# Layer-norm statistics of a vision tower, made by ScalarE and GpSimd instead of VectorE

**Profile.** How to read it: one execution, slowest core, us unless ns; L and a number is a source line. 1 busy time by engine, 2 the same in 40 slices (tenths; PEclk the granted TensorE clock), 3 DMA queues, 4 the chain that set the end, 5 groups by cost and what they waited for, 6 DMA issues and landing times.

```text
span 5104.9 us, 109972 instructions
## 1 busy us (share of the span) xinstructions
PE 4706.4 (92%) x28684; PEld 3948.8 (77%) x28684; DVE 4858.5 (95%) x25009; ACT 3031.7 (59%) x8460; POOL 2894.8 (57%) x4758
## 2 busy tenths in 40 slices
PE   5899999999999999999999999999999999999995
PEld 4787887787887787787778777778777877878873
DVE  2899999999999999999999999999999999999996
ACT  2466566566566566566566566566565565665653
POOL 2555655655655655655655655555556556555553
PEclk8999999999999999999999999999999999999996
DMA  3121121111111112112112112112111211211110
GB/s 80 24 31 24 27 29 22 27 26 27 27 26 27 27 23 30 27 23 30 27 23 30 27 23 31 27 23 30 27 23 29 29 23 27 31 22 27 26 18 3
DMA packets 322794, 137.80 MB, mean 27 GB/s; under 512 B 222382, under 2 KB 321620, under 8 KB 321876
## 3 DMA queue, kind: packets, MB, share of 16 engines
q1 hardware_dynamic: 322100, 129.80, 17.5%
HBM read 81.53 MB, written 9.63 MB: 18 GB/s over the span
## 4 chain that ended last, share of the span: by engine, by line
DVE 70%; PE 14%; issue 8%; POOL 5%; ACT 2%; SPq 0%; DVEq 0%; DMA 0%; POOLq 0%; ACTq 0%
DVE sc L1206 34%; DVE m L1201 30%; PE TOKB L352 4%; DVE z L1227 3%; PE PROJ L385 1%; PE PROJ L405 1%; PE S L436 1%; PE AVB L463 1%; PE PTB L448 1%; DVE mn L1227 1%; PE S L431 1%; DVE bn L1148 1%; POOL z L1015 1%; POOL rv L1012 1%; DVE bn L1162 1%
## 5 line engine op out<-in xcount | busy, mean ns | idle before, releaser
L1206 DVE MATCH_REPLACE8 sc<-m,sc 128x196 f32<-128x196 f32 (+1 forms) x7296 | 2436.9, 337 | 0.0
L1201 DVE MAX8 m<-sc 128x8 f32<-128x196 f32 (+1 forms) x7296 | 2205.1, 341 | 123.9 <-issue 76.7
L1005 POOL TENSOR_TENSOR xs<-xs,se 128x392 f32<-128x392 f32 x576 | 586.5, 1018 | 1076.9 <-ACT xs L735 1076.9
L742 ACT ACTIVATE z<-z,mn 128x196 f32<-128x196 f32 (+1 forms) x1216 | 546.5, 455 | 410.1 <-DVE mn L1227 407.3
L352 PE MATMUL TOKB<-w_tok,x_side 128*98 128x193 f32 x3072 | 673.9, 373 | 0.0
L1012 POOL TENSOR_TENSOR rv<-rs,mone 128x2 f32<-128x2 f32 (+1 forms) x640 | 447.5, 699 | 398.1 <-ACT z L742 397.9
L352 PEld LDWEIGHTS TOKB<-w_tok,x_side 128*98 128x98 f32 x3072 | 649.5, 307 | 4.3
L1015 POOL TENSOR_SCALAR z<-z,rv 128x196 f32<-128x196 f32 (+1 forms) x1216 | 564.0, 475 | 63.6
L385 PE MATMUL PROJ<-xnT,w_qkv 96*128 96x196 f32 x3072 | 595.0, 346 | 0.8 <-ACT xnT L705 0.6
L352 PE MATMUL TOKB<-w_tok,xw 128*98 128x193 f32 x3072 | 563.1, 337 | 29.5 <-DVE w_tok L1128 20.0
L436 PE MATMUL S<-kT,qz 128*128 128x196 f32 x2304 | 570.8, 349 | 0.0
(11 more groups left out here) (164 smaller groups left out, 7855.5 us busy)
## 6 DMA issues: line engine op xcount, KB each, us to landing
xw<-in_x SPq DMA_DIRECT2D x384, 182.0 KB
qz<-qT SPq DMA_DIRECT2D x768, 48.0 KB, 2.1
out_tokens<-o SPq DMA_DIRECT2D x64, 147.0 KB
xw<-in_x SPq DMA_DIRECT2D x384, 7.0 KB
w_tok<-in_wcorner SPq DMA_DIRECT2D x1, 2304.0 KB
ql<-qT SPq DMA_DIRECT2D x128, 6.0 KB, 1.9
w_qkv<-in_wqkv SPq DMA_DIRECT2D x1, 1728.0 KB
xq<-in_wcenter SPq DMA_DIRECT2D x1, 1152.0 KB
```

Source lines behind the costliest of these rows:

```text
L742: last = A(z[i][0:rows, j, :], z[i][0:rows, j, :], ACT.Exp, bias=mn[i][0:rows, j:j + 1], scale=-1.0, accum_out=rs[i][0:rows, j:j + 1])
L1005: ins = P.tensor_tensor(t[:], t[:], m_, ALU.add)
L1201: V.max(top[0:rows, t, :], t_sc[0:rows, j, :]).then_inc(steps, 1)
L1206: V.match_replace(out=t_sc[0:rows, j, :], in_to_replace=top[0:rows, t, :], in_values=t_sc[0:rows, j, :], imm_value=-BIG).then_inc(steps, 1)
```

**Timings so far.**

| | before |
|---|---|
| time, median of 3 runs | 5102.94 us |
| lowest and highest | 5099.24 and 5117.29 us |
| span of the profiled execution, its own time | 5104.9 us |
| PE (TensorE matmul) busy | 4706.4 us (92%) |
| DVE (VectorE) busy | 4858.5 us (95%) |
| ACT (ScalarE) busy | 3031.7 us (59%) |
| POOL (GpSimd) busy | 2894.8 us (57%) |
| chain of work that ended last | DVE 70%, PE 14%, issue 8%, POOL 5%, ACT 2% |

**Task.**

```python
def _layernorm(x, axis=-1, eps=1e-05):
    m = jnp.mean(x, axis=axis, keepdims=True)
    v = jnp.var(x, axis=axis, keepdims=True)
    return (x - m) / jnp.sqrt(v + eps)
...
    # attention, x: (64, 196, 192)
    dots = jnp.einsum('bhid,bhjd->bhij', q, k) * scale[None, :, None, None]
    se = dots.mean(axis=1, keepdims=True)
    dots = jnp.where(diag, neg_inf, dots)
    _, idx = jax.lax.top_k(dots, int(n * 0.75))
    keep = jnp.zeros((b, h, n, n), dtype=bool).at[bi, hi, ii, idx].set(True)
    attn = jax.nn.softmax(jnp.where(keep, dots, neg_inf) + se, axis=-1)
...
    # mixture of experts: l2_normalize(x) = x / (|x| + 1e-6)
    Xn = l2_normalize(X, axis=-1)
    logits = jnp.einsum('bmd,dnp->bmnp', Xn, sp)
    D = jax.nn.softmax(logits, axis=1)
    C = jax.nn.softmax(logits.reshape(b, m, n * p), axis=2).reshape(b, m, n, p)
    X_tilde = jnp.einsum('bmd,bmnp->bnpd', Xn, D)
    H = gelu(jnp.einsum('bnpd,ndh->bnph', X_tilde, W_down) + b_down)
    Y = jnp.einsum('bnpd,bmnp->bmd', jnp.einsum('bnph,nhd->bnpd', H, W_up) + b_up, C)
...
    h = _L0_tok_ref(x, ...)
    h = h + _L0_attn_ref(_layernorm(h, axis=-1), ...)
    h = h + _L0_ffn_ref(_layernorm(h, axis=-1), ...)
```

**Patch.** VectorE no longer makes the sums, means and variances of the two layer norms. The sum over the features comes from ScalarE's copies out of PSUM, by an accumulator: of `ys` for the first norm (the sum of the bias `bvec` is made once at the start and added), and of `h2`, in two copies instead of one, for the second. GpSimd turns the sums into negated means. Then ScalarE makes a pass over each half with the function Square and that mean as its bias, whose accumulator gives the sum of squared deviations (`spread1`, `spread2`); what it writes beside that into `xn` and `xf` is overwritten later. GpSimd's `norm1` and `norm2` start from these sums. `norm2` is called at g = 5 instead of g = 4, and `mean2` stands at its former place. The semaphores and tiles of the old way go. The prologue and the epilogue get the same calls.

```diff
             def take_tokens(n):
                 act.wait_ge(tok_rstd, n + 1)
                 for ic in range(2):
-                    last = nc.scalar.mul(ys[:, ic, :], tok_view[:, ic, 0:DIM], t_rstd[:, ic:ic + 1])
+                    last = A(ys[:, ic, :], tok_view[:, ic, 0:DIM], ACT.Identity, scale=t_rstd[:, ic:ic + 1],
+                             accum_out=ysum[:, ic:ic + 1])
                 last.then_inc(tok_ys, 1)
+
+            def spread1(n):
+
+                act.wait_ge(tok_h, n + 1)
+                for ic in range(2):
+                    last = A(xn[:, ic, :], h[:, ic, :], ACT.Square, bias=l_nm[:, ic:ic + 1], accum_out=dev1[:, ic:ic + 1])
+                last.then_inc(dev1_done, 1)
 
             def take_unit(n, par, u):
                 act.wait_ge(proj_mm, n * UNITS + u + 1)
...
 
             def take_h2(m):
                 act.wait_ge(out_mm, m + 1)
-                nc.scalar.copy(h2[:].rearrange("p i d -> p (i d)"), MISC[0:TC, 0:2 * DIM]).then_inc(h2_done, 1)
+                for ic in range(2):
+                    last = A(h2[:, ic, :], MISC[0:TC, ic * DIM:(ic + 1) * DIM], ACT.Identity, accum_out=hsum[:, ic:ic + 1])
+                last.then_inc(h2_done, 1)
+
+            def spread2(m):
+
+                act.wait_ge(mean2_done, m + 1)
+                for ic in range(2):
+                    last = A(xf[:, ic, :], h2[:, ic, :], ACT.Square, bias=f_nm[:, ic:ic + 1], accum_out=dev2[:, ic:ic + 1])
+                last.then_inc(dev2_done, 1)
 
             def take_xf(m):
                 act.wait_ge(xf_turned, m + 1)
...
                         take_unit(b, par, U_V)
                         take_unit(b, par, U_V + 1)
                     if g == 4:
+                        if follows:
+                            spread1(n)
                         if past:
                             take_h2(m)
                         take_unit(b, par, U_V + 2)
                         take_unit(b, par, U_V + 3)
+                    if g == 5 and past:
+                        spread2(m)
                     if g == 5 and follows:
                         take_unit(n, npar, U_QK)
                         take_unit(n, npar, U_QK + 1)
...
 
             def add_bias(n):
                 pool.wait_ge(tok_ys, n + 1)
+                step(P.tensor_tensor(l_a[:], ysum[:], bsum[:], ALU.add), 1)
+                P.tensor_scalar(l_nm[:], l_a[:], -1.0 / DIM, None, ALU.mult)
                 P.tensor_tensor(h[:], ys[:], bvec[:], ALU.add).then_inc(tok_h, 1)
+                pool.sem_clear(pool_step)
 
             def norm1(n, par):
-                pool.wait_ge(mv1_done, n + 1)
+                pool.wait_ge(dev1_done, n + 1)
                 gate(pool)
-                step(P.tensor_scalar(l_a[:], mv1[:, :, 1], LN_EPS, None, ALU.add), 1)
+                step(P.tensor_scalar(l_a[:], dev1[:], 1.0 / DIM, LN_EPS, ALU.mult, ALU.add), 1)
                 step(P.tensor_tensor(l_rstd[:], l_a[:], mhalf[0:TC, 0:2], ALU.pow), 2)
-                step(P.tensor_scalar(l_nm[:], mv1[:, :, 0], -1.0, None, ALU.mult), 3)
-                step(P.tensor_tensor(l_nb[:], l_nm[:], l_rstd[:], ALU.mult), 4)
+                step(P.tensor_tensor(l_nb[:], l_nm[:], l_rstd[:], ALU.mult), 3)
                 for ic in range(2):
                     P.tensor_scalar(xn[:, ic, :], h[:, ic, :], l_rstd[:, ic:ic + 1], l_nb[:, ic:ic + 1], ALU.mult, ALU.add)
                 if not isinstance(n, int) or n > 1:
...
                 last.then_inc(normed, 1)
                 pool.sem_clear(pool_step)
 
+            def mean2(m):
+                pool.wait_ge(h2_done, m + 1)
+                gate(pool)
+                P.tensor_scalar(f_nm[:], hsum[:], -1.0 / DIM, None, ALU.mult).then_inc(mean2_done, 1)
+
             def norm2(m):
-                pool.wait_ge(mv2_done, m + 1)
+                pool.wait_ge(dev2_done, m + 1)
                 gate(pool)
-                mean, var = mv2[:, :, 0], mv2[:, :, 1]
-                P.tensor_scalar(f_a[:], var, LN_EPS, None, ALU.add)
-                P.tensor_scalar(f_nm[:], mean, -1.0, None, ALU.mult)
-                step(P.tensor_scalar(f_b[:], var, float(DIM), None, ALU.mult), 1)
+                step(P.tensor_scalar(f_a[:], dev2[:], 1.0 / DIM, LN_EPS, ALU.mult, ALU.add), 1)
                 P.tensor_tensor(f_r[:], f_a[:], mhalf[0:TC, 0:2], ALU.pow)
-                step(P.tensor_tensor(f_c[:], f_b[:], half[0:TC, 0:2], ALU.pow), 2)
+                step(P.tensor_tensor(f_c[:], dev2[:], half[0:TC, 0:2], ALU.pow), 2)
                 step(P.tensor_tensor(f_b[:], f_c[:], f_r[:], ALU.mult), 3)
                 step(P.tensor_scalar(f_c[:], f_b[:], L2_EPS, None, ALU.add), 4)
                 step(P.tensor_tensor(f_d[:], f_c[:], mone[0:TC, 0:2], ALU.pow), 5)
...
                     if g == 3 and follows:
                         add_bias(n)
                     if g == 4 and past:
+                        mean2(m)
+                    if g == 5 and past:
                         norm2(m)
                     if g == 9 and left > 1:
                         sums(b + 2)
...
                     V.tensor_tensor(bvec[:, ic, :], TOKB[0:TC, 0:DIM], tokb[:], ALU.add)
                 V.tensor_copy(wsum[:], TOKB[:, DIM:2 * DIM]).then_inc(init_v, 1)
                 dve.wait_ge(init_v, 2)
+                V.tensor_reduce(out=bsum[:], in_=bvec[:], axis=AX.X, op=ALU.add)
                 dve.wait_ge(init_dve, 2)
                 for i in range(STEPS):
                     if i == INNER_STEPS:
...
                     last = V.tensor_reduce(out=slot_f[:, kc * EP:(kc + 1) * EP],
                                            in_=slot_sq[:, kc, :].rearrange("k (n p) -> k p n", n=NE), axis=AX.X, op=ALU.add)
                 last.then_inc(init_dve, 1)
-
-            def stats1(n):
-                dve.wait_ge(tok_h, n + 1)
-                for ic in range(2):
-                    last = V.bn_stats(bn1[:, ic, :], h[:, ic, :])
-                last.then_inc(bn1_done, 1)
-
-            def aggregate1(n):
-                dve.wait_ge(bn1_done, n + 1)
-                gate(dve)
-                for ic in range(2):
-                    last = V.bn_aggr(mv1[:, ic, :], bn1[:, ic, :])
-                last.then_inc(mv1_done, 1)
-
-            def stats2(m):
-                dve.wait_ge(h2_done, m + 1)
-                gate(dve)
-                for ic in range(2):
-                    last = V.bn_stats(bn2[:, ic, :], h2[:, ic, :])
-                last.then_inc(bn2_done, 1)
-
-            def aggregate2(m):
-                dve.wait_ge(bn2_done, m + 1)
-                gate(dve)
-                for ic in range(2):
-                    last = V.bn_aggr(mv2[:, ic, :], bn2[:, ic, :])
-                last.then_inc(mv2_done, 1)
 
             def slot_max(m):
                 dve.wait_ge(logits, m + 1)
...
                     if r == 0 and not (zero(b) and u == 0):
                         dve.wait_ge(chain[1 - k], 2 * ROUNDS * (3 if u == 1 else 2))
                         dve.sem_clear(chain[1 - k])
-                    if u == 2 and follows:
-                        if r == 0:
-                            stats1(b + 1)
-                        if r == 1:
-                            aggregate1(b + 1)
-                    if u == 2 and past:
-                        if r == 4:
-                            stats2(b - 1)
-                        if r == 5:
-                            aggregate2(b - 1)
                     if u == 4 and r == 1 and past:
                         slot_max(b - 1)
                 for t, (g, j, rows) in enumerate(tiles):
```

More of the change, by code:

```diff
@@ L144, in tower @@
         hb = [sb(f"hb{i}", [TC, 2, DIM]) for i in range(2)]
-        bn1 = sb("bn1", [TC, 2, 6])
-        mv1 = sb("mv1", [TC, 2, 2])
+        bsum = sb("bsum", [TC, 2])
+        ysum = sb("ysum", [TC, 2])
+        dev1 = sb("dev1", [TC, 2])
         l_a = sb("l_a", [TC, 2])
@@ L174, in tower @@
         h2 = sb("h2", [TC, 2, DIM])
-        bn2 = sb("bn2", [TC, 2, 6])
-        mv2 = sb("mv2", [TC, 2, 2])
+        hsum = sb("hsum", [TC, 2])
+        dev2 = sb("dev2", [TC, 2])
         f_a = sb("f_a", [TC, 2])
@@ L222, in tower @@
         pool_step = sem("pool_step")
-        bn1_done, mv1_done, xn_ready = sem("bn1_done"), sem("mv1_done"), sem("xn_ready")
+        dev1_done, xn_ready = sem("dev1_done"), sem("xn_ready")
         proj_mm, proj_out = sem("proj_mm"), sem("proj_out")
@@ L231, in tower @@
         av_mm, av_out = sem("av_mm"), sem("av_out")
-        out_mm, h2_done, bn2_done, mv2_done, xf_ready = (
-            sem("out_mm"), sem("h2_done"), sem("bn2_done"), sem("mv2_done"), sem("xf_ready"))
+        out_mm, h2_done, mean2_done, dev2_done, xf_ready = (
+            sem("out_mm"), sem("h2_done"), sem("mean2_done"), sem("dev2_done"), sem("xf_ready"))
         xf_turned, xf_copied, logits, lg_max, lg_exp = (
@@ L903, in _ @@
             take_tokens(0)
+            spread1(0)
             for u in range(U_V):
@@ L916, in _ @@
             take_av(e, 2)
```

(7 more changed lines are left out.)

**After the run.** Run time went up by 8.1%.

| | before | after |
|---|---|---|
| time, median | 5103.4 us (4 runs) | 5512.6 us (4 runs) |
| lowest and highest | 5099.24 and 5117.29 us | 5510.78 and 5520.19 us |
| ratio to before, 95% interval | | 1.0807 [1.0784, 1.0829] |
| span of the profiled execution | 5104.9 us | 5509.0 us |
| mean granted clock of TensorE | 0.966 | 0.901 |

The account below looks back on a forecast made before the run. VectorE was taken to set the pace; xf 2 us late against 1.2 us of slack would cancel its gain and add 0.8 us an image, 51 us, to 5154 us, discounted to 5135 us, range 5025 to 5205.

Parts of the forecast that it names:

- VectorE sets the pace: VectorE makes every image's selection passes nearly without a break; up to 128 us, 1.7 to 2 us an image, leave it.
- ScalarE has room: ScalarE, at 59% busy, can take the added passes and accumulator reads, some 4 us an image.
- xf comes some 2 us later: On GpSimd, norm2 moves behind 2.9 us of add_mean and normalise, less 0.4 us and about 0.5 us saved.
- The logits end 3.4 us behind xf: TensorE, already waiting for xf, ends the logits at 2556.98, 3.4 us behind xf in the trace before the change.
- 1.2 us of slack ahead of `slot_max`: On VectorE, logits end at 2556.98 and the pass before slot_max at 2558.16, so 1.2 us of lateness is free.
- a new wait there: In slot_max VectorE loses its gain to waiting for logits, and about 0.8 us more an image, 51 us in 64.
- a discount: The summed time of 5154 us was lowered to 5135 us, as the wait in slot_max may be shorter.
- The other side that was named: xf's delay stays under the slack, nearly the whole saving remains: about 4995 us; chance of over 0.5% faster 0.28.

**Why the prediction was right about the direction and wrong about the size.**

The main cause: the change calls the second norm's `norm2` one group later on GpSimd, its output xf comes late, TensorE idles ahead of its transposes and falls to half its clock, and VectorE waits for the logits that are made from xf. Moving that one call in the kernel before, with nothing else changed, gave 5570.21 us (one run) against 5093.58 us. All of the change's new work with `norm2` back at its former place, and ScalarE's pass and the mean ahead of it moved earlier too, gave 5072.58 us. So the place makes the loss, and ScalarE's added work does not.

Two steps of the prediction failed: the delay of xf was taken as 2 us and was 4.0 us, and the time from xf to the logits was taken as fixed at 3.4 us and became 6.3 us behind a fallen clock. Step by step:

- VectorE sets the pace, and the change takes 1.7 to 2 us an image off it: the relief is real, if smaller. With only the first norm changed the kernel took 0.9884 of the time before, 58 us less or 0.9 us an image, which is half of that sum. With both norms changed, the turn of VectorE that had held the statistics took 7.8 us instead of 9.0 (2648.69 to 2656.52, against 2539.05 to 2548.06), 1.2 us less. And VectorE no longer sets the pace then: the chain that ended last is TensorE's by 83%.
- ScalarE has room: right, and the work was half of what was put down for it. Its busy time rose from 3031.7 to 3157.7 us, 2.0 us an image instead of 4.
- xf comes some 2 us later: this term was mis-sized. Measured from the end of VectorE's selection in turn u = 1, which never held statistics, xf ended 14.5 us behind it before (2553.55 against 2539.05) and 18.5 us after (2667.16 against 2648.69), 4.0 us later. (From the end of turn u = 2 it is 5.5 and 10.6 us, 5.1 us later, because VectorE's own 1.2 us of relief count there too.) The prediction added up the busy time of the work that now stands ahead of `norm2`, 2.9 us, and took off 0.4 us for a shorter `norm2` and 0.5 us for an earlier start of the first norm. But that work waits too: `norm2` began 4.7 us behind its former place (2662.48 against 2657.82), as GpSimd's add_mean stood idle for 1.73 us until ScalarE had copied the scores, which ScalarE does behind copies that wait for TensorE. With `norm2` moved alone, and nothing added on ScalarE, that idle time was 1.4 us. The first norm began 0.7 us later against the selection of turn u = 1, not earlier, and was shorter, so that the former place of `norm2` came 0.2 us earlier; `norm2` itself got 0.5 us shorter.
- The logits end 3.4 us behind xf: this was taken from the trace of before as fixed, and it is not. TensorE had idled for 4.57 us, its granted clock (the share of the full clock) fell to 0.50, and the logits ended 6.3 us behind xf. The whole stretch to the next scores took 13.7 us instead of 7.7. The prediction had no term for the clock. When the idle time was filled with matmuls that the result does not use, the clock stayed up, and the ratio to before fell from 1.081 to 1.037 (one run): by this a little over half of the loss is the clock.
- 1.2 us of slack ahead of `slot_max`, and a new wait there: right. It is where VectorE lost the time, 463.7 us in 64 waits instead of 10.0. The slack was read from one image whose xf was late already: there xf ended 5.5 us behind the selection of turn u = 2, in most images 4.8, and the median slack was 1.9 us.

With the measured terms the same sum comes near: 4.0 us for xf and 2.9 us for the slower logits, less 1.2 us of slack, is 5.7 us an image or 365 us, beside the measured 409 us; the other 44 us are not assigned. With the 1.2 us of relief that VectorE lost again it is the wait of 6.9 us in front of the logits in the image shown. The forecast of 5135 us fell short because 2.0 stood there for 6.9, and what came out was then made smaller by a discount. That it had the direction right is no luck: the late xf and the wait in `slot_max` were forecast and came.

The other side that was named, that xf's delay stays under the slack and the saving remains, did not come, but the kernel with `norm2` at its former place approaches it: 0.9956 of the time before. It did not reach the whole saving, since 84.5 us of the wait for the logits remained.

**What to carry to other kernels.**

When a change moves a step in an engine's program, follow its result to the engine that is next to the limit, and count not only the busy time of what now stands ahead of it but what that work waits for. If the nearly saturated TensorE gets a new wait, read the granted clock behind existing waits of that length: here the matmuls behind a wait of 4.6 us took about 6 us longer. A move of work and its place in the order can be tried apart; here all of the work with `norm2` at its former place was a gain of 0.4%, and the later place of `norm2` alone a loss of 9%.

**What the hardware showed.**

The granted clock fell behind waits of 4.6 us (to 0.50) and not behind waits of 1.2 us at the same place, in a kernel whose TensorE is busy for over 90% of the span. Before the change it was lowered there in the last two images alone, behind waits of 3.0 and 7.2 us. Behind waits between these it went both ways: with only the first norm changed it was lowered behind waits of 1.5 and 1.8 us in three images, and stayed up behind one of 1.6 us. In the changed kernel it stayed at 0.50 through 12.4 us in which TensorE had hardly a break, the window from the transposes on:

```profile
2667.30:2679.70 12.40, 12.39 (x45) 11.25 (x46) 6.17 (x32) 4.38 (x11) 0.46 (x1) 0.50 0.00 0
```

The price of one wait was thus more than the wait itself: 4.57 us idle, where it had been 1.19 us, and 6.0 us more for the matmuls behind it.
